# Channel mix in high and low parts, the second query group brought to its rows by DMAs, on eight cores

### What does this kernel compute?

```python
# time mix: token shift, decays, the recurrence, group norm, gate
x = x + att * g @ Wo.T
xn2 = _ln(x, ln2_w, ln2_b)
sx2 = _token_shift(xn2, state[:, i0])
xk = xn2 + sx2 * ffn_maa_k
xr = xn2 + sx2 * ffn_maa_r
rr = sigmoid(xr @ ffn_Wr.T)            # channel mix
kk = square(relu(xk @ ffn_Wk.T))
x = x + rr * (kk @ ffn_Wv.T)
# cross attention
a = _layer_norm(audio_kv, ln_gamma, ln_beta)
Q, K, V = x @ Wq.T, a @ Wk.T, a @ Wv.T  # by heads
attn = softmax(Q K^T * scale)
return x + tanh(gate) * (attn V) @ Wo.T
```

### What does the change do?

The products with fWr and fWv are made of three fp32r matmuls each: x high by weight high, x low by weight high, x high by weight low. ScalarE makes the high parts, VectorE the low parts (in place over the weight and the input). The high part of fWr lies where the small weights of the first stage lay, that of fWv in slot 0, where fWk lay. The query rows, which share that place, are written only once the last product with fWv is done; their rows of ones come by a DMA that ScalarE issues then, in place of a GpSimd memset. Of the queries, only group 0 is laid by engines (N_LAID is 1); group 1 gets one subtraction over 128 partitions on VectorE in place of four over 32, no copies on ScalarE, and 12 DMAs of its own, and those of groups 2 and 3 are issued when these have landed. The order of TASKS changes, eight idle matmuls before the first `later` task go, and K_FILL, the low parts of the weights and the mask load move. The rest merges or renames semaphores.

```diff
-TASKS = [("bonus", 0), ("decay", 0), ("values", 0), ("decay", 1), ("later", 0), ("total", 0), ("bonus", 1),
-         ("later", 1), ("bonus", 2), ("bonus", 3), ("values", 1), ("keys", 0), ("keys", 1), ("gate", 0), ("gate", 1),
-         ("gate", 2), ("state", 0), ("gate", 3), ("rows", 0), ("rows", 1), ("rows", 2), ("rows", 3), ("rows", 4),
...
+TASKS = [("bonus", 0), ("decay", 0), ("decay", 1), ("later", 0), ("bonus", 1), ("later", 1), ("bonus", 2),
+         ("total", 0), ("values", 0), ("values", 1), ("keys", 0), ("keys", 1), ("gate", 0), ("gate", 1),
+         ("bonus", 3), ("gate", 2), ("state", 0), ("gate", 3), ("rows", 0), ("rows", 1), ("rows", 2), ("rows", 3),
...
-          ("context", 5): 18, ("context", 6): 19, ("context", 7): 20, ("value weight", 0): 4, ("value weight", 1): 6,
-          ("value weight", 2): 7, ("value weight", 3): 8, ("key weight", 0): 25, ("key weight", 1): 26,
-          ("key weight", 2): 27, ("key weight", 3): 27, ("receptance", 0): 22}
+          ("context", 5): 18, ("context", 6): 19, ("context", 7): 20, ("value weight", 0): 2, ("value weight", 1): 4,
+          ("value weight", 2): 7, ("value weight", 3): 7, ("key weight", 0): 27, ("key weight", 1): 28,
+          ("key weight", 2): 28, ("key weight", 3): 28, ("receptance", 0): 22}
...
-K_FILL = [2, 5, 7, 10, 13, 16, 24]
+K_FILL = [2, 5, 7, 11, 14, 18, 24]
-N_LAID = 2
+N_LAID = 1
...
+    W_high["fWr"] = at("high_fWr", places["maa1"], [P, ET, E], F32R)
...
 # SyncE
         def place_queries(g0, g1):
 
-            sp.wait_ge(rows_set, Q_ONES)
+            sp.wait_ge(fv_filled, ET)
             sp.wait_ge(query_low, lows(g1))
...
-        place_queries(N_LAID, G)
+        place_queries(1, 2)
+        sp.wait_ge(query_placed, 16 * 3 * GH)
+        place_queries(2, G)
         place_keys(G - 1)
...
 # GpSimd
-        pool.wait_ge(fr_filled, ET // 2)
-        pool.memset(q_rows[MASK_ROW:NR].bitcast(F32), 1.0).then_inc(rows_set, 1)
...
 # ScalarE
+        for t in range(ET):
+            ffn_weight_high("fWr", t)
         act.wait_ge(st_ready, NU)
...
+        key_parts(1, 1)
         act.preload_act_table(ACT.Tanh)
-        key_parts(1, 1)
+        act.wait_ge(xkr_ready, 2 * ET)
+        for t in range(ET):
+            ffn_input_high("fWr", t, xr)
         key_parts(2, 0)
         key_parts(2, 1)
...
+        ffn_weight_high("fWv", 0)
+        for t in range(ET):
+            act.wait_ge(kk_ready, t + 1)
+            ffn_input_high("fWv", t, kk)
+            if t < ET - 1:
+                ffn_weight_high("fWv", t + 1)
...
+        act.wait_ge(fv_filled, ET)
+        act.dma_start(q_rows[MASK_ROW:NR].bitcast(F32).rearrange("r g j (n p) -> r (g j n) p", p=P),
+                      ones[0:NR - MASK_ROW, :].unsqueeze(1).to_broadcast([NR - MASK_ROW, G * GH * QT, P])).then_inc(q_ones_set, 16)
...
-        for g in range(N_LAID, G):
+        for g in range(2, G):
             query_high_part(g)
-            lay_query(1, 2 * (g - N_LAID))
-            lay_query(1, 2 * (g - N_LAID) + 1)
...
 # VectorE
+        for t in range(ET):
+            ffn_weight_low("fWr", t)
         dve.wait_ge(x_own_loaded, 32)
...
         key_parts(1, 1)
+        for t in range(ET):
+            ffn_input_low("fWr", t, xr)
         key_parts(2, 0)
...
+        for t in range(ET):
+            ffn_weight_low("fWv", t)
+            ffn_input_low("fWv", t, kk)
...
 # TensorE
         def pre_later(n, t):
-            if (n, t) == (0, 0):
-                keep_multiplying(8)
...
+        def ffn_product(to, n, t, m):
+
+            if m == 0:
+                pe.wait_ge(f_low_made, FFN.index(n) * ET + t + 1)
+                pe.wait_ge(x_low_made, FFN.index(n) * ET + t + 1)
+            return three_parts(to, tile_of(W_high[n], t, m), tile_of(W_low[n], t, m), x_high[n][:, t, :], x_low[n][:, t, :],
+                               t == 0, t == ET - 1)
...
         for m in range(ET):
-            ins = rows(bank[:, 4 + m // 2, m % 2 * Q:(m % 2 + 1) * Q], [(tile_of(W["fWr"], t, m), xr[:, t, :]) for t in range(ET)])
+            for t in range(ET):
+                ins = ffn_product(bank[:, 4 + m // 2, m % 2 * Q:(m % 2 + 1) * Q], "fWr", t, m)
...
-        pe.wait_ge(*weight_loaded("fWv"))
-        pe.wait_ge(kk_ready, ET)
-        for m in range(ET):
-            rows(bank[:, m, 0:Q], [(tile_of(W["fWv"], t, m), kk[:, t, :]) for t in range(ET)]).then_inc(fv_filled, 1)
+        for m in range(ET):
+            for t in range(ET):
+                ins = ffn_product(bank[:, m, 0:Q], "fWv", t, m)
+            ins.then_inc(fv_filled, 1)
```

More of the change, by code:

```diff
@@ L123 @@
 NRS = 6
-TASKS = [("bonus", 0), ("decay", 0), ("values", 0), ("decay", 1), ("later", 0), ("total", 0), ("bonus", 1),
-         ("later", 1), ("bonus", 2), ("bonus", 3), ("values", 1), ("keys", 0), ("keys", 1), ("gate", 0), ("gate", 1),
-         ("gate", 2), ("state", 0), ("gate", 3), ("rows", 0), ("rows", 1), ("rows", 2), ("rows", 3), ("rows", 4),
-         ("rows", 5), ("rows", 6), ("rows", 7), ("carried", 0), ("carried", 1)]
+TASKS = [("bonus", 0), ("decay", 0), ("decay", 1), ("later", 0), ("bonus", 1), ("later", 1), ("bonus", 2),
+         ("total", 0), ("values", 0), ("values", 1), ("keys", 0), ("keys", 1), ("gate", 0), ("gate", 1),
+         ("bonus", 3), ("gate", 2), ("state", 0), ("gate", 3), ("rows", 0), ("rows", 1), ("rows", 2), ("rows", 3),
+         ("rows", 4), ("rows", 5), ("rows", 6), ("rows", 7), ("carried", 0), ("carried", 1)]
 PLACE = {task: i for i, task in enumerate(TASKS)}
@@ L154 @@
         _used += _time
-LOW_AT = {("context", 0): 12, ("context", 1): 13, ("context", 2): 15, ("context", 3): 15, ("context", 4): 16,
-          ("context", 5): 18, ("context", 6): 19, ("context", 7): 20, ("value weight", 0): 4, ("value weight", 1): 6,
-          ("value weight", 2): 7, ("value weight", 3): 8, ("key weight", 0): 25, ("key weight", 1): 26,
-          ("key weight", 2): 27, ("key weight", 3): 27, ("receptance", 0): 22}
+LOW_AT = {("context", 0): 12, ("context", 1): 13, ("context", 2): 14, ("context", 3): 16, ("context", 4): 17,
+          ("context", 5): 18, ("context", 6): 19, ("context", 7): 20, ("value weight", 0): 2, ("value weight", 1): 4,
+          ("value weight", 2): 7, ("value weight", 3): 7, ("key weight", 0): 27, ("key weight", 1): 28,
+          ("key weight", 2): 28, ("key weight", 3): 28, ("receptance", 0): 22}
 KEYS_READ_AT, STATE_READ_AT = (12, 13), 17
-BONUS_OUT_AT = (9, 10, 11, 13)
+BONUS_OUT_AT = (9, 11, 11, 14)
 CARRIED_BEHIND = {10: 2, 13: 3}
-BEHIND = {("values", 0): [("value weight", 0), ("value weight", 1)],
-          ("decay", 1): [("value weight", 2), ("value weight", 3)], ("total", 0): [("context", 4)],
-          ("later", 1): [("context", 5), ("context", 6)], ("values", 1): [("context", 7)],
+BEHIND = {("decay", 1): [("value weight", 0)], ("later", 0): [("value weight", 1)],
+          ("later", 1): [("context", 4), ("context", 5)], ("total", 0): [("context", 6)],
+          ("values", 0): [("value weight", 2), ("value weight", 3)], ("values", 1): [("context", 7)],
           ("keys", 0): [("context high", 0)],
@@ L193 @@
 N_PLACED = 16 * (3 * GH + 1)
+FFN = ["fWr", "fWv"]
+SPLIT_ORDER = ["Wv2", "Wk2"] + FFN
 PAIRED, AHEAD = 2, 2
@@ L267, in layer @@
     W = {n: at(f"w_{n}", pS + SLOT * s, [P, ET, E]) for s, names in enumerate(SLOTS) for n in names}
-    W_high = {n: at(f"high_{n}", pS + SLOT * s, [P, ET, E], F32R) for n, s in (("Wv2", 5), ("Wk2", 3))}
-    W_low = {n: at(f"low_{n}", pS + SLOT * s, [P, ET, E], F32R) for n, s in (("Wv2", 0), ("Wk2", 2))}
+    W_high = {n: at(f"high_{n}", pS + SLOT * s, [P, ET, E], F32R) for n, s in (("Wv2", 5), ("Wk2", 3), ("fWv", 0))}
+    W_high["fWr"] = at("high_fWr", places["maa1"], [P, ET, E], F32R)
+    W_low = {n: at(f"low_{n}", pS + SLOT * s, [P, ET, E], F32R) for n, s in
+             (("Wv2", 0), ("Wk2", 2), ("fWr", 1), ("fWv", 5))}
     c = at("c", places["c"], [P, ET, S2])
@@ L324, in layer @@
     rr = at("rr", pH, [P, ET, Q])
+    x_high = {"fWr": at("xr_high", pM + 10256, [P, ET, Q], F32R),
+              "fWv": at("kk_high", pV + 1032 * 4, [P, ET, Q], F32R)}
+    x_low = {"fWr": at("xr_low", pM + 1032, [P, ET, Q], F32R),
+             "fWv": at("kk_low", pM, [P, ET, Q], F32R)}
     x3 = at("x3", pV + 1032 * 5, [P, ET, Q])
@@ L335, in layer @@
     o = at("o", pS + 4 * SLOT, [P, G, 2 * Q])
-    maskf = at("maskf", places["maa1"], [1, S2], F32R)
-    mask8 = at("mask8", places["maa2g"], [1, S2], U8)
+    maskf = at("maskf", places["con"], [1, S2], F32R)
+    mask8 = at("mask8", places["dec2"] + 136, [1, S2], U8)
     rsum = at("rsum", places["dec2"], [P, 2, Q])
@@ L346, in layer @@
     EXP, ATT, KQ, LAST_SUM = 2, 6, 7, 6
-    Q_ONES = G
     vec_loaded, con_loaded, ident_loaded = sem("vec_loaded"), sem("con_loaded"), sem("ident_loaded")
@@ L367, in layer @@
     low_filled, low_read = sem("low_filled"), sem("low_read")
-    c_summed, c_centred = sem("c_summed"), sem("c_centred")
```

(89 more changed lines are left out.)

### Where does the old version spend its time?

How to read it: one execution, slowest core, us unless ns; L and a number is a source line. 1 busy time by engine, 2 the same in 40 slices (tenths; PEclk the granted TensorE clock), 3 DMA queues, 4 the chain that set the end, 5 groups by cost and what they waited for, 6 DMA issues and landing times.

```text
span 267.9 us, 4071 instructions; the slowest of 8 cores (265.9 to 267.9 us)
## 1 busy us (share of the span) xinstructions
PE 244.3 (91%) x1478; PEld 168.3 (63%) x1478; DVE 205.1 (77%) x356; ACT 115.2 (43%) x211; POOL 130.4 (49%) x96
## 2 busy tenths in 40 slices
PE   0698998999999999999999899997988999998995
PEld 0554657885534777676568688884745555665663
DVE  2597897899799999898563786049889786879873
ACT  2377404595640812413350453107416455557540
POOL 1000541068797999999654000310017979688000
PEclk9999999999999999999999999999999999999999
DMA  6999996299998484200840786684036600000002
GB/s 129 260 300 330 301 292 189 79 265 333 245 273 214 108 246 130 78 2 0 313 157 2 191 204 137 143 199 158 0 79 139 141 2 0 3 0 2 2 2 78
DMA packets 17380, 38.35 MB, mean 143 GB/s; under 512 B 2782, under 2 KB 4735, under 8 KB 16976
## 3 DMA queue, kind: packets, MB, share of 16 engines
q1 hardware_dynamic: 16768, 36.51, 49.5%
q10 hardware_dynamic: 592, 1.59, 1.9%
HBM read 29.87 MB, written 1.06 MB: 115 GB/s over the span
## 4 chain that ended last, share of the span: by engine, by line
PE 72%; DVE 10%; DMA 4%; issue 3%; SPq 3%; ACT 2%; POOL 2%; POOLq 1%; ACTq 1%; DVEq 0%
PE bank L1286 16%; PE bank L1405 6%; PE bank L1648 5%; PE bank L1297 5%; PE bank L1406 5%; PE bank L1407 5%; DMA ctok<-in_ctok 4%; PE bank L1671 3%; PE bank L1418 3%; PE bank L1691 3%; SPq L465 3%; DVE mx L1206 3%; PE bank L1493 3%; PE bank L1714 3%; PE bank L1482 3%
## 5 line engine op out<-in xcount | busy, mean ns | idle before, releaser
L1206 DVE TENSOR_REDUCE mx<-bank 128x1 f32<-128x512 f32 x64 | 41.8, 685 | 8.5 <-PE bank L1648 7.7
L933 ACT ACTIVATE pt<-bank 128x1024 f32<-128x1024 f32 x32 | 31.5, 1024 | 25.0 <-PE bank L1671 24.2
L1054 DVE TENSOR_TENSOR_SCAN st<-bank,kv 128x256 f32<-128x256 f32 x64 | 40.3, 673 | 2.0 <-POOL rs L653 2.0
L653 POOL TENSOR_TENSOR rs<-st,r_sb 128x514 f32<-128x514 f32 x32 | 37.9, 1193 | 3.5 <-DVE st L1054 1.8
L1648 PE MATMUL bank<-k_rows,q_rows 97*128 97x512 f32 x64 | 26.6, 446 | 6.1 <-DVE mx L1206 3.4
L684 POOL TENSOR_TENSOR acc<-acc,pt 128x1024 f32<-128x1024 f32 x12 | 29.0, 2416 | 2.3 <-ACT pt L933 1.5
L1044 DVE TENSOR_TENSOR kv<-vb,bank 128x512 f32<-128x512 f32 x32 | 21.7, 682 | 3.4 <-DMA vb<-v_rows 1.3
L1648 PEld LDWEIGHTS bank<-k_rows,q_rows 97*128 97x128 f32 x64 | 11.5, 187 | 17.3 <-issue 8.9
L1671 PE MATMUL bank<-q_rows,k_rows 98*128 98x256 f32 x128 | 18.8, 288 | 1.2 <-ACT pt L933 0.8
L1671 PEld LDWEIGHTS bank<-q_rows,k_rows 98*128 98x128 f32 x128 | 17.3, 190 | 2.9 <-ACT pt L933 1.4
L589 POOL TENSOR_TENSOR mix_value<-mix_value,xn 128x512 f32<-128x512 f32 x3 | 3.5, 1150 | 30.1 <-DVE mix_recept L993 30.1
(11 more groups left out here) (216 smaller groups left out, 544.3 us busy)
## 6 DMA issues: line engine op xcount, KB each, us to landing
vb<-v_rows SPq DMA_DIRECT2D x16, 512.0 KB, 9.3
k_rows<-k_part SPq DMA_DIRECT2D x48, 128.0 KB
ctok<-in_ctok SPq DMA_DIRECT2D x2, 1024.0 KB, 10.4
w_Wv<-in_Wv SPq DMA_DIRECT2D x2, 1024.0 KB, 14.6
w_Wk<-in_Wk SPq DMA_DIRECT2D x2, 1024.0 KB, 16.2
c<-in_cT SPq DMA_DIRECT2D x2, 1024.0 KB, 17.0
w_Wo<-in_Wo SPq DMA_DIRECT2D x2, 1024.0 KB, 6.5
w_Wr<-in_Wr SPq DMA_DIRECT2D x1, 1024.0 KB, 18.8
```

The source lines that it names most:

```text
L653: pool.tensor_tensor(rs[:, u % NRS], st[:, u % 2], r_sb[:, u // NPAIR, :].unsqueeze(1).to_broadcast([P, PAIR, OWN]), ALU.mult).then_inc(rs ...
L933: act.activation(pt[step % NPT][:].rearrange("p (e j) q -> p e (j q)", e=2), bank[:, e:e + 2, :], ACT.Exp, scale=SCALE).then_inc(exp_done, 1)
L1054: ins = dve.tensor_tensor_scan(st[:, u % 2, i, 1:OWN], bank[:, WPS + m // 2, m % 2 * KV:(m % 2 + 1) * KV], kv[:, u % 2, i, :], 0.0, ALU.mu ...
L1206: dve.reduce_max(mx[:, g % 2, i % HALF, n:n + 1], bank[:, tile % 2, :], AX.X).then_inc(scores_read, 1)
```

### What were the times without the change?

| | before |
|---|---|
| median of 3 runs | 269.92 us (269.84 to 270.2) |
| the profiled execution's own time | 269.73 us |
| its span (slowest core, first to last instruction) | 267.9 us |
| spans of the 8 cores | 265.9 to 267.9 us |
| granted TensorE clock, mean by core | 0.998 to 1.000 |
| TensorE matmul busy | 244.3 us (91%) |
| VectorE busy | 205.1 us (77%) |
| GpSimd busy | 130.4 us (49%) |
| ScalarE busy | 115.2 us (43%) |
| chain that ended last, share of TensorE | 72% |

### Faster or slower?

Run time went down by 1.1%.

| | before | changed |
|---|---|---|
| median | 269.88 us (4 runs, 269.73 to 270.2) | 266.26 us (4 runs, 265.93 to 268.44) |
| ratio, 95% interval | | 0.9887, [0.9864, 0.991] |
| profiled execution's own time, its span | 269.73, 267.9 us | 266.42, 264.5 us |
| spans of the 8 cores | 265.9 to 267.9 us | 261.9 to 264.5 us |

The account below looks back on a forecast made before the run. It took TensorE to bound the kernel where the change acts. Gains of 2.4 + 1.3 + 0.7 + 0.5 = 4.9 us, less about 0.6 for new waits, gave 269.9 - 4.3 = 265.6 us, between 263.8 and 267.8.

Parts of the forecast that it names:

- four gains: Products with fWr and fWv 2.4 us, queries 1.3, recurrence 0.7, K_FILL 0.5; sum 4.9 us before new waits.
- The products, 2.4 us: Products with fWr and fWv: three fp32r matmuls, 0.36 us against 0.43, save 0.075 us on each of 32, 2.4 in all.
- The way to slower: Products with fWr and fWv: weight loads make each fp32r matmul about 0.19 us, losing 4.5 us, ending near 272.5; slower 0.05.
- The queries, 1.3 us: Group 1's queries: of VectorE's four subtractions of 0.42 us on the chain, one stays, saving 1.3 us.
- The recurrence, 0.7 us: Recurrence: dropping idle matmuls, half of a 1.79 us chain piece, gives 0.9 us, counted as 0.7 because GpSimd is busy.
- The filler in the variance's wait, 0.5 us: Before the variance: K_FILL puts one more piece into the wait of 0.85 us, saving 0.5 us.
- 0.6 us in all: Whole kernel: about 0.6 us of new waits, taken off the summed gain of 4.9 us.
- The ones "about when the first score wants them": Query rows of ones, before the first score: their DMA should land about when that score wants them; no size given.

### Why was the prediction nearly right, and which of its terms were not?

The main cause of the gain is the channel mix: its 32 products with fWr and fWv, each made of three fp32r matmuls in place of one plain f32 product, took 11.36 us in place of 13.8 (64 records of 0.216 us). Two kernels with the recurrence as before, one with the products in parts and one with plain ones, took 266.3 and 268.95 us, 2.6 us apart, and the stretch from the first product with fWk to the first query product was 18.4 and 20.8 us. The other gain is 1.5 us from group 1's queries. The prediction was 265.6 us with a range of 263.8 to 267.8; measured were 266.26, a gain of 3.6 us in place of 4.3. The number came out close in part by luck, since two of its four gains (the recurrence, and the filler net of what took it back, 1.2 us together) did not arrive and the losses were not those it had in mind. By terms:

- **The products, 2.4 us: right, as mechanism and as size, in their own stretch.** The price, 0.12 us a matmul of 256 columns, came from other fp32r matmuls with 98 rows; with 128 rows it was 0.118. The way to slower, a matmul bound by its weight load at 0.19 us, didn't come: the loads show 0.187 us each, but run beside the matmuls. Inside the block no wait for the new high and low parts showed. But making the parts was not free: from the last sum to the first product with fWk the changed kernel took 27.5 us, and 27.1 on all cores once its products were plain again.
- **The queries, 1.3 us: the mechanism right, the size a little low.** With group 1 laid by engines again, the time from the first maximum to the first exponential was 19.9 to 20.0 us on all eight cores, in place of 18.4. Three subtractions, 0.45 us apart, make 1.35 of the 1.5; for the rest I have no row. The twelve DMAs held nothing up: from the first exponential to the output both kernels take 61.3 us.
- **The recurrence, 0.7 us: the step that failed.** It read the stage as a full TensorE that loses eight idle matmuls, with GpSimd as the limit. The reading was wrong by half: the chain piece of 1.79 us for 16 records was all eight of them, at two records a matmul, so 1.79 us went and not 0.9. On four cores the stage did gain, 0.8 to 1.0 us: the first sum came 0.1 to 0.3 us sooner, and from there to the last sum took 0.7 us less. On the other four the new order put ScalarE's high part of the first value-weight tile ahead of the read that TensorE waits for, and the load of that weight wasn't there: ScalarE waited 2.5 to 3.2 us, GpSimd 0.8 to 1.5 for ScalarE, VectorE's scan for GpSimd. The first sum came 0.6 to 1.3 us later than before. The slowest core sets the time, so the stage gave nothing: with the whole old recurrence put back, idle matmuls too, the kernel took 266.3 us, the same. The cause was tested by making these parts later: the first stretch was then 13.3 to 13.4 us on all cores. That kernel was slower all the same, 268.3 us; GpSimd's moved operations held up an addition on VectorE for up to 2.7 us, and on two cores VectorE also waited 1.2 and 2.1 us for values to land. The order here can't be judged by one engine.
- **The filler in the variance's wait, 0.5 us: it worked, for 0.4 us, and was taken back.** It put one more piece of the key product into a wait of TensorE of 0.85 us before the variance. In the two kernels with this filler and plain products (one with the new recurrence, one with the old), the time from the last sum to the first product with fWk was 27.1 us on all cores, in place of 27.5; TensorE there waits 0.83 us for xk, which VectorE makes, so a further piece would give nothing. In the changed kernel it is 27.5 again: VectorE starts the second addition of the squares 0.46 us behind the end of the first, in place of 0.1, so the variance and all that follows come 0.35 us later. The profile names ScalarE's squares for that wait, but all four had ended 0.34 us before. What holds it is not shown, only that it comes and goes with the products in parts. The prediction had counted nothing for such a wait beyond its 0.6 us in all.
- **The ones "about when the first score wants them": late by up to 0.6 us.** On the four cores where the profile names the DMA as what the first score waited for, it landed 3.8 to 4.0 us after its issue. With group 0's ones set by a GpSimd memset of 0.95 us, the first maximum followed the first query product by 4.1 to 4.2 us on all cores, in place of 4.2 to 4.8. The forecast had counted 0.6 us for all new waits, and this was most of it.

Terms: 2.4 + 1.5 for the two right ones, 0.4 - 0.4 for the filler and what takes it back, 0.0 to -0.6 for the ones, and from 0.3 + 0.7 to -0.6 - 0.4 for the recurrence. On core 7, the slowest of the profiled run, that is 2.4 + 1.5 - 0.6 - 0.6 - 0.4 = 2.3 us, and its span is 2.4 us shorter than before. On core 1 it is 2.3 + 1.5 - 0.5 + 0.1 + 0.7 = 4.1 us, and its span is 4.6 us shorter; 0.3 of the rest is that its first scan began earlier. The measured 3.6 lies between, as the slowest core differs from run to run.

Open: plain products in the changed order took 271.65 us, 5.4 above the changed kernel, of which the products make 2.0 to 2.4. In its profile the slowest core lost 4.4 us in the recurrence, where TensorE's clock fell behind the wait for the load. In all ten runs of that kernel some core's mean granted clock was 0.992 or lower, in the changed kernel in one of four. Why was not tried; nor whether the eight idle matmuls alone would have kept the clock up, nor what holds VectorE's second addition for 0.35 us.

### What carries over to other kernels?

Where TensorE is full, three fp32r matmuls of 256 columns (0.355 us) beat one plain f32 product (0.43 us), if other engines have room to make the parts; look for what the parts cost outside the products as well, 0.4 us here. When work is moved ahead on an engine that runs in order, look first at what it waits for: one tile placed before its load has landed held ScalarE, GpSimd, VectorE and TensorE in turn, and only on some cores. Price a stage by the slowest of the eight cores, and see whether a wait that is filled doesn't come back as the next one. Count records before pricing them: a plain f32 matmul shows as two.

### What did the runs show of the hardware?

- **An addition on VectorE can be held up while GpSimd works.** The one addition in the recurrence whose operands both lie in SBUF (128x512) took 0.69 to 0.86 us on most cores of the changed order, 1.25 on most cores before, 1.92 on core 7 of the changed kernel and 3.36 in the kernel with later low parts, where three GpSimd operations of 1.3 us followed each other beside it and it ended 0.55 us after the last. VectorE's products with one operand in PSUM beside it kept their 0.69 us. By the Trainium skill, "SBUF — State Buffer", section "Who interferes with whom", a VectorE instruction with two SBUF inputs contends with a GpSimd instruction that reads SBUF, over ports that the two share; the trace agrees, as only the addition with both operands in SBUF grew.
- **A short idle time can be followed by a slower clock.** On core 3 of the kernel with old recurrence and plain products, TensorE idled for 3.4 of 4 us, and its granted clock was then 0.50, 1.2 GHz, for the next 4. By the Trainium skill, "TensorE: Matmul & The Clock Gate", section "What's actually happening", the clock is at one of two levels, by how busy the engine has been of late; the trace agrees with both levels.
- **A DMA of 32 KB to two partitions took 3.8 to 4.0 us to land on the cores of the changed kernel that waited for it, and 6.98 us on one core of the kernel with old recurrence and plain products**, where DMAs of the same 32 KB over 32 partitions landed in 1.9. Which of the partitions, the rows or the traffic beside it makes the difference was not tried.
